# A graph convolution's layer sums: one product of 512 columns, or two of 256 into one accumulator

## What was changed

The low and the high part are multiplied by one strip block in two products of 256 columns, both into columns 0 to 255 of one accumulator. The self loop is a 1 on the diagonal of the count strip's own block, added by GpSimd before the degrees are summed and before the strip is stored; the store moves from the end of a tile's ScalarE stage into the next tile's. The copy of the low sum, the two GpSimd adds and VectorE's add of the two sums go, as does the addition of 1 to the degrees. The check sum of all degrees grows by one per padded node.

```diff
@@ -116,6 +116,7 @@
         iota_row_g = sb(gnn, "iota_row_g", [P, P, WC], F16)
         iota_g = sb(gnn, "iota_g", [P, T, WIN, WC], F16)
         iota_part = sb(gnn, "iota_part", [P, 1])
+        ident_h = sb(gnn, "ident_h", [P, P], F16)
         ones_h = sb(gnn, "ones_h", [P, 1], F16)
         half_tile = sb(gnn, "half_tile", [P, 2, L])
         ones_f = sb(gnn, "ones_f", [P, P])
@@ -227,6 +228,8 @@
                     pool.wait_ge(const_set, 1)
                     g.affine_select(out=ident[:, :], in_=ident[:, :], compare_op=ALU.not_equal, fill=1.0,
                                     base=0, pattern=[[-1, P]], channel_multiplier=1).then_inc(const_set, 1)
+                    pool.wait_ge(const_set, 2)
+                    g.tensor_copy(ident_h[:, :], ident[:, :])
 
                 @block.vector
                 def _(dve):
@@ -457,8 +460,8 @@
         strip_stored = [sem(f"strip_stored{u}") for u in range(2)]
         PAIRS = -(-NG // 2)
         keys_made, src_made, tile_ch, tile_scale = (sem(s) for s in ("keys_made", "src_made", "tile_ch", "tile_scale"))
-        hots_made, win_done, win_out, deg_made, deg_out, base_ch = (
-            sem(s) for s in ("hots_made", "win_done", "win_out", "deg_made", "deg_out", "base_ch"))
+        hots_made, win_done, win_out, deg_made, deg_out, base_ch, loops_added = (
+            sem(s) for s in ("hots_made", "win_done", "win_out", "deg_made", "deg_out", "base_ch", "loops_added"))
         with ExitStack() as ph:
             ev = sb(ph, "ev", [P, 2, WPT, WC, 2])
             key_rel = sb(ph, "key_rel", [P, 2, WPT, WC], F16)
@@ -471,7 +474,6 @@
             win_ps = [ps(ph, f"win_ps{i}", [P, GW, 512]) for i in range(2)]
             xr = sb(ph, "c_xr", [P, 2, D])
             xt = sb(ph, "c_xt", [P, 2, KC, P])
-            deg1 = sb(ph, "deg1", [P, T])
             xt_ps = ps(ph, "c_xt_ps", [P, 512])
             h_ps = ps(ph, "c_h_ps", [P, 512])
             deg_ps = [ps(ph, f"deg_ps{i}", [P, 512]) for i in range(2)]
@@ -514,11 +516,14 @@
                         if is_tile(t):
                             tt = bass.ds(t, 1)
                             pool.wait_ge(deg_out, t + 1)
-                            nc.gpsimd.tensor_tensor(deg1[:, tt], degs[:, tt], ones_f[:, 0:1], ALU.add).then_inc(tile_ch, 1)
-                            pool.wait_ge(tile_ch, 2 * t + 1)
-                            nc.gpsimd.tensor_tensor(dinv[:, tt], deg1[:, tt], neg_half[:, 0:1], ALU.pow).then_inc(tile_ch, 1)
-                            pool.wait_ge(tile_ch, 2 * t + 2)
+                            nc.gpsimd.tensor_tensor(dinv[:, tt], degs[:, tt], neg_half[:, 0:1], ALU.pow).then_inc(tile_ch, 1)
+                            pool.wait_ge(tile_ch, t + 1)
                             nc.gpsimd.tensor_tensor(scale_up[:, 0, tt], dinv[:, tt], sigma[:, 0, 0:1], ALU.mult).then_inc(tile_scale, 1)
+                        t = k - 2
+                        if is_tile(t):
+                            pool.wait_ge(win_out, (t + 1) * NG)
+                            own = strip[:, u, bass.ds(t, 1), :].rearrange("p a d -> p (a d)")
+                            nc.gpsimd.tensor_tensor(own, own, ident_h[:, :], ALU.add).then_inc(loops_added, 1)
                     pipeline(pool, T, 4, 2, stage)
 
                 @block.vector
@@ -570,7 +575,7 @@
                 def _(pe):
                     def degrees(t, u):
 
-                        pe.wait_ge(win_out, (t + 1) * NG)
+                        pe.wait_ge(loops_added, t + 1)
                         if late(t, 2):
                             pe.wait_ge(deg_out, t - 1)
                         for s in range(T):
@@ -617,6 +622,11 @@
 
                 @block.scalar
                 def _(act):
+                    def store(t, u):
+                        act.wait_ge(loops_added, t + 1)
+                        act.dma_start(count_tab[bass.ds(t, 1), :, :].rearrange("a p m -> p (a m)"),
+                                      strip[:, u, :, :].rearrange("p s d -> p (s d)")).then_inc(strip_stored[u], 16)
+
                     def deg_copy(t, u):
                         act.wait_ge(deg_made, t + 1)
                         nc.scalar.activation(degs[:, bass.ds(t, 1)], deg_ps[u][:, 0:1], ACT.Copy).then_inc(deg_out, 1)
@@ -646,6 +656,8 @@
                                         strip[:, u, :, P - part:P],
                                         win_ps[b][:, full, 0:KEYS].rearrange("p (s d) -> p s d", d=WIN)[:, :, 0:part], ACT.Copy)
                                 last.then_inc(win_out, 1)
+                                if g == 2 and is_tile(k - 1) and late(k, 1):
+                                    store(k - 1, 1 - u)
                                 if g == 6 and is_tile(k - 1) and late(k, 1):
                                     deg_copy(k - 1, 1 - u)
                             act.wait_ge(x_turned, k + 1)
@@ -653,10 +665,8 @@
                                 act.wait_ge(prod, k - 1)
                             nc.scalar.activation(xt[:, u, :, :].rearrange("p c n -> p (c n)"), xt_ps[:, 0:D],
                                                  ACT.Copy).then_inc(xt_copied, 1)
-                            act.wait_ge(win_out, (k + 1) * NG)
-                            act.dma_start(count_tab[bass.ds(k, 1), :, :].rearrange("a p m -> p (a m)"),
-                                          strip[:, u, :, :].rearrange("p s d -> p (s d)")).then_inc(strip_stored[u], 16)
                         elif k == T:
+                            store(k - 1, 1 - u)
                             deg_copy(k - 1, 1 - u)
                     pipeline(act, T, 4, 2, stage)
 
@@ -670,7 +680,7 @@
                 def _(dve):
                     nc.vector.tensor_reduce(part_sum[:, :], degs[:, :], AX.X, ALU.add).then_inc(total_made, 1)
                     dve.wait_ge(total_done, 1)
-                    nc.vector.tensor_scalar(flag[:, :], total_ps[0:1, :], float(E), None, ALU.is_equal).then_inc(flag_made, 1)
+                    nc.vector.tensor_scalar(flag[:, :], total_ps[0:1, :], float(E + T * P), None, ALU.is_equal).then_inc(flag_made, 1)
 
                 @block.tensor
                 def _(pe):
@@ -961,8 +971,6 @@
             loads = [len(range(r, T, RING)) for r in range(RING)]
             DEPTH = 4
             with ExitStack() as ph:
-                low = sb(ph, "low", [P, 2, D])
-                own = sb(ph, "own", [P, 2, D])
                 total = sb(ph, "total", [P, 2, D])
                 xr = sb(ph, "xr", [P, 2, D])
                 xt = sb(ph, "xt", [P, 2, KC, P])
@@ -1005,10 +1013,12 @@
 
                                     if first == 0:
                                         pe.wait_ge(c_loaded[r], i * loads[r] * 16 + (k - r) * (16 // RING) + 16)
-                                        await_slot(pe, both, i, k, RING)
+                                        await_slot(pe, biased, i, k, RING)
                                     for s in range(first, end):
-                                        last = nc.tensor.matmul(acc[r][:, :], strips[:, r, s * P:(s + 1) * P],
-                                                                h_ab[i % 2][:, s, :], start=s == 0, stop=s == T - 1)
+                                        for part in range(2):
+                                            last = nc.tensor.matmul(acc[r][:, 0:D], strips[:, r, s * P:(s + 1) * P],
+                                                                    h_ab[i % 2][:, s, part * D:(part + 1) * D],
+                                                                    start=s == 0 and part == 0, stop=s == T - 1 and part == 1)
                                     if end == T:
                                         last.then_inc(strip_done, 1)
 
@@ -1061,10 +1071,6 @@
                                         else:
                                             act.dma_start(x_in[:, r % 2, :], x[bass.ds(k * P, P), :])\
                                                .then_inc(x_in_loaded[r % 2], 16)
-                                    if is_tile(k):
-                                        act.wait_ge(strip_done, i * T + k + 1)
-                                        await_slot(act, both, i, k, 2)
-                                        nc.scalar.activation(low[:, r % 2, :], acc[r][:, D:2 * D], ACT.Copy).then_inc(low_out, 1)
                                     if i == L - 1:
                                         return
                                     t, u, n = k - 1, (r - 1) % 2, i + 1
@@ -1110,10 +1116,8 @@
                                     u = r % 2
                                     if is_tile(k):
                                         g = i * T + k
-                                        dve.wait_ge(own_added, g + 1)
-                                        v.tensor_tensor(total[:, u, :], acc[r][:, 0:D], low[:, u, :], ALU.add).then_inc(both, 1)
-                                        dve.wait_ge(both, g + 1)
```

(15 more changed lines are left out.)

## What the kernel has to compute

```python
# graph half, on layernorm(x): self loops are appended to the edges
row = concatenate([src, arange(n)]); col = concatenate([dst, arange(n)])
deg = segment_sum(ones, col); dinv = rsqrt(deg); norm = dinv[row] * dinv[col]
for i in range(3):
    h = x @ W[i]
    h = segment_sum(h[row] * norm[:, None], col) + b[i]
    x = relu(layernorm(h) * gamma[i] + beta[i])
# scan half, on layernorm(x + graph half)
for _ in range(30):
    h = h + 0.01 * tanh(h)
    h = layernorm(silu(h)) @ W.T + b
```

## Where the time went without the edit

| what | value |
|---|---|
| median of 3 runs (lowest, highest) | 4139.1 us (4132.41, 4142.93) |
| profiled execution: time, span | 4133.44 us, 4131.8 us |
| busy share of the span: TensorE, VectorE, GpSimd, ScalarE | 91%, 57%, 46%, 40% |
| granted TensorE clock, mean | 0.965 |
| count stage, 150 to 750 us: VectorE, TensorE, GpSimd busy | 562.32, 478.48, 385.60 us of 600 |
| second layer sum, 1,365 to 1,920 us: TensorE, VectorE busy | 553.79, 140.84 us of 555 |
| the same: granted TensorE clock | 1.00 |
| third layer sum, 1,945 to 2,455 us: TensorE busy | 508.79 us of 510 |
| TensorE idle ahead of the layer products: on strip loads, on issue | 36.7 us (4 times), 21.1 us (36 times) |

### Profiler output for the unedited kernel

How to read it: one execution, slowest core, us unless ns; L and a number is a source line. 1 busy time by engine, 2 the same in 40 slices (tenths; PEclk the granted TensorE clock), 3 DMA queues, 4 the chain that set the end, 5 groups by cost and what they waited for, 6 DMA issues and landing times. The chain is left out here.

```text
span 4131.8 us, 73676 instructions
## 1 busy us (share of the span) xinstructions
PE 3765.5 (91%) x21504; PEld 2515.9 (61%) x21505; DVE 2371.1 (57%) x6888; ACT 1635.8 (40%) x2438; POOL 1899.7 (46%) x1641
## 2 busy tenths in 40 slices
PE   0388887799999999999999985999999999999999
PEld 0255555444444444444444434888888888888888
DVE  4699999322222222222444437777777777777776
ACT  0366666211111111111000004666666666666665
POOL 1366676211111111111111115777777777777776
PEclk8799999899999999999999997999999999999999
DMA  6244444433332433333444420000000000000001
GB/s 139 52 141 129 144 128 142 164 137 139 140 140 93 172 138 133 135 138 127 169 167 158 162 88 1 0 0 0 0 0 0 0 0 0 0 0 0 0 0 62
DMA packets 176182, 344.80 MB, mean 83 GB/s; under 512 B 121715, under 2 KB 150885, under 8 KB 151040
## 3 DMA queue, kind: packets, MB, share of 16 engines
q1 hardware_dynamic: 144170, 255.31, 18.5%
q10 hardware_dynamic: 19062, 87.47, 5.4%
q0 software_dynamic: 12896, 1.38, 0.7%
HBM read 255.56 MB, written 88.51 MB: 83 GB/s over the span
## 5 line engine op out<-in xcount | busy, mean ns | idle before, releaser
L1481 PE MATMUL h_ps<-w_scan,zt 128*128 128x256 f32 x5880 | 1411.6, 380 | 0.0
L1481 PEld LDWEIGHTS h_ps<-w_scan,zt 128*128 128x128 f32 x5880 | 1055.3, 191 | 108.5
L1010 PE MATMUL acc<-h_split,strips 128*128 128x512 f16 x4802 | 1049.3, 381 | 19.3 <-DMA strips<-count_tab 18.1
L1447 POOL TENSOR_TENSOR h<-h,scan_h 128x1792 f32<-128x1792 f32 x210 | 840.8, 4004 | 18.7 <-ACT h L1375 18.7
L1409 DVE SCALAR_TENSOR_TENSOR scan_h<-h_ps,zrs,b_up 128x256 f32 (+1 forms) x1421 | 621.6, 473 | 391.6 <-PE h_ps L1481 389.3
L1010 PEld LDWEIGHTS acc<-h_split,strips 128*128 128x128 f16 x4802 | 469.9, 98 | 585.9 <-DMA strips<-count_tab 12.8
L1067 ACT ACTIVATE low<-acc 128x256 f32<-128x256 f32 x147 | 56.3, 383 | 1482.7 <-PE acc L1010 1482.7
L1114 DVE TENSOR_TENSOR total<-acc,low 128x256 f32<-128x256 f32 x147 | 62.4, 425 | 869.4 <-POOL low L1165 869.4
L592 PE MATMUL win_ps<-hot_key,hot_src 128*128 128x294 f16 x2156 | 387.6, 316 | 165.9 <-DVE hot_key L563 134.4
L1010 PE MATMUL acc<-state,strips 128*128 128x512 f16 x2401 | 528.4, 380 | 6.9 <-DMA strips<-count_tab 5.7
L1165 POOL TENSOR_TENSOR low<-low,own 128x256 f32<-128x256 f32 x147 | 106.5, 725 | 915.2 <-ACT low L1067 915.2
(11 more groups left out here) (144 smaller groups left out, 2303.8 us busy)
## 6 DMA issues: line engine op xcount, KB each, us to landing
strips<-count_tab SPq DMA_DIRECT2D x147, 1568.0 KB, 6.5
count_tab<-strip ACTq DMA_DIRECT2D x49, 1568.0 KB, 5.4
ev<-key_tab SPq DMA_DIRECT2D x686, 2.0 KB, 1.7
ev<-key_tab POOLq DMA_DIRECT2D x392, 2.0 KB, 1.9
state<-in_x_dram SPq DMA_DIRECT2D x1, 6144.0 KB
x_in<-in_x_dram ACTq DMA_DIRECT2D x48, 128.0 KB, 6.7
out_dram<-scan_h SPq DMA_DIRECT2D x6, 896.0 KB
key_tab<-keys SPq DMA_DIRECT2D x1, 1664.0 KB, 13.2
```

The lines of the kernel that those rows point to most:

```text
L1010: last = nc.tensor.matmul(acc[r][:, :], strips[:, r, s * P:(s + 1) * P], h_ab[i % 2][:, s, :], start=s == 0, stop=s == T - 1)
L1447: nc.gpsimd.tensor_tensor(h2[:, u, :, :], h2[:, u, :, :], scan_h[:, bass.ds((k % G) * TS, TS), :], ALU.add).then_inc(h2_done, 1)
L1481: last = nc.tensor.matmul(h_ps[j][:, a * D:(a + 1) * D], zt[:, u, 4 * j + 2 * a + c, :], w_scan[:, c, :], start=c == 0, stop=c == KC - 1)
```

## Forecast, written ahead of the run

The prediction took TensorE to bound the layer sums, where the change acts. From 4,139 us it added 18 for products and 1 for the count stage, less 1.5 at the tail: about 4,157 us, range 4,134 to 4,195.

## Measured

The kernel needs nearly the same time, 0.49% more.

The changed kernel takes 4,153.92 us, median of 7 runs (4,151.5 to 4,163.46); the kernel before, measured beside it, 4,135.27 us, median of 7 (4,126.88 to 4,142.93). The ratio is 1.0049, 95% interval 1.0035 to 1.0063 (the two medians alone give 1.0045): 0.5% slower, some 19 us.

The account below looks back on a forecast made before the run.

Parts of the forecast that it names:

- The columns stay, the products double, and each further one costs about 2.5 ns, 18 us in all: Layer sums on TensorE: same columns streamed, 7,203 products added, 2.5 ns more per pair of products, 18 us.
- The added weight loads hide: Layer sums on TensorE: 7,203 added weight loads, 25 ns each beside one-column products, should hide behind products of over 100 ns.
- The far end, 10 ns per pair or 70 us: Layer sums: scaling 294 columns in 129 ns gives 113 ns for 256, 10 ns more per pair, some 70 us.
- The removed copy and adds are hidden, and about 1.5 us comes back behind the last strip: ScalarE's copy, GpSimd's and VectorE's adds run beside the next strip's products; exposed only behind the last strip, about 1.5 us back.
- The count stage loses about 1 us at its end: Count stage, paced by VectorE: GpSimd's larger add per tile, with store and degrees behind it, adds 1 us at the end.
- The way out: Layer sums: cost per product follows columns, pair takes 215.7 ns, time 4,138 us; chances 0.10 faster, 0.36 the same.

## Afterwards

### Why the prediction was right

The kernel became slower because TensorE, which sets the pace of the layer sums (inside them it waits for strips for some 11 us in either kernel), pays about 2.5 ns for each product beside the time of its columns, and the change doubled the products from 7,203 to 14,406. Whether the product itself costs it, or the change to the weights that each product has loaded, isn't told apart; a further load without a product cost nothing. Point by point:

- *The columns stay, the products double, and each further one costs about 2.5 ns, 18 us in all.* The mechanism is right, and the size came out. A strip took 10.70 us instead of 10.57, and the layer sums 1,700.8 us instead of 1,682.4: 18.4 us, 2.55 ns for each of 7,203 further products. With only the split put into the old kernel the ratio was 1.0044 (1.0027 to 1.0060), against 1.0049 (1.0035 to 1.0063) for the whole change; with everything but the split it was 1.0001 (0.9991 to 1.0010). How close the size came is in part luck. It was read from the old trace, where two f32 products of 128 columns took 220 ns together and one of 256 columns 217.5, from rows printed to 10 ns, four times the difference. The start times that the trace keeps to the nanosecond put the f32 products of 128 columns 109.0 ns apart and those of 256 columns 216.5 (medians over the layer sums): 1.5 ns per pair, some 11 us in all. That fp16 products would pay what f32 products pay was assumed as well. The Trainium skill, "TensorE: Matmul & The Clock Gate", section "Wait — 56ns, not 53.3ns?", states a fixed cost of about 2.5 ns per matmul at the faster clock, downstream of decode, with 55.6 ns for 128 columns and 215.7 for 512. The traces here agree: 55.8 ns (10.94 us over 196) and 215.7 (10.57 over 49), at a granted clock of 1.00, the 2.4 GHz level, in these strips.
- *The added weight loads hide.* Right. With the loads doubled and the products left alone the kernel took 4,130.36 us against 4,132.34, ratio 1.0001 (0.9991 to 1.0010); a strip took 10.58 us, against 10.57. Behind products of 128 columns they still hid: a product with its load took 55.8 ns there, and no stretch of about 25 ns per load appeared.
- *The far end, 10 ns per pair or 70 us, scaled from products of 294 columns that ran at 129 ns.* It did not come: the pair costs 2.6 ns more than one product. The reading was off, too: 129 ns scale to 112 ns for 256 columns, not to 113, and the row doesn't show 129. Eight of those products span 1.22 us from the first start to the last end, and the last one lasts 0.29 us, so they start 133 ns apart; scaled in the same way that is 116 ns for 256 columns, 16 ns per pair and some 115 us. Even the 70 us would have ended at some 4,208 us, above the range's upper end of 4,195. Those products of the count stage read other operands, so their pace was no price for these; why they take 133 ns wasn't tried.
- *The removed copy and adds are hidden, and about 1.5 us comes back behind the last strip.* Right: from the last product's start to the scan's input it was 28.7 us instead of 30.5, 1.8 us less. The 162.8 us of ScalarE's copy and GpSimd's add that went (56.3 and 106.5), and more, were beside TensorE's products for all tiles but the last.
- *The count stage loses about 1 us at its end.* Not shown. The first layer product started 1.3 us later in the changed kernel, but with the self loops alone it started at 776.5 us, ahead of the 776.8 of the kernel before; over the six kernels profiled that start lies between 774.3 and 778.1 us.
- *The way out, that the cost follows the columns so that a pair takes 215.7 ns.* It took 218.4, and the way out is ruled out by four products of 128 columns in place of one of 512: 10.94 us per strip, where the columns alone would have left 10.57.

The predicted sum was 4,157 us on a base of 4,139; the base itself came out at 4,135.27 in the runs beside the result. The step that was forecast is 17.5 us, the measured one 18.65 between the medians.

### What to carry to other kernels

Where TensorE is the limit, count its products as well as its columns: read the pace as start to start over a whole run of products, and price a cut as the number of further products times the fixed cost that two widths in the same trace show. Read such a cost over many products in a row, here 49 and more: a cost of 2.5 ns doesn't show in a row of two products printed to 10 ns. Work taken off engines that wait for TensorE was worth only the stretch behind its last product, here 1.8 us for all that was removed. The self loop on the diagonal of the counts can be had without cutting the product that feeds on it: that kernel took 4,131.99 us against 4,132.34.

### What the runs showed of the hardware that was not expected

The fixed cost doesn't show at the lower clock. Each of the two later layer sums begins, behind a wait of TensorE of over 5 us for a strip, with some us at a granted clock of 0.50, the 1.2 GHz level. The first products of the second sum there, before and after:

```profile
1354.91 4.43 PE L1010 MATMUL acc<-state,strips 128*128 128x512 f16 x10 [5.74 <-DMA strips<-count_tab]
```

```profile
1361.79 4.42 PE L1019 MATMUL acc<-state,strips 128*128 128x256 f16 x20 [5.76 <-DMA strips<-count_tab]
```

Ten products of 512 columns took 4.43 us and twenty of 256 columns 4.42, and most of them started 427 and 213 ns apart: the cut cost nothing at this level, and the loss was made at a granted clock of 1.00.

GpSimd's add on the strip and VectorE's one-hot operation slow each other. Timelines of the kernel after, VectorE first, then GpSimd:

```profile
400.68 7.46 DVE L568 TENSOR_TENSOR hot_key<-iota_g,key_rel 128x2352 f16<-128x2352 f16 x6
416.52 7.23 DVE L568 TENSOR_TENSOR hot_key<-iota_g,key_rel 128x2352 f16<-128x2352 f16 x6
```

```profile
402.06 1.56 POOL L526 TENSOR_TENSOR strip<-strip,ident_h 128x128 f16 x1
...
412.00 0.42 POOL L526 TENSOR_TENSOR strip<-strip,ident_h 128x128 f16 x1 [1.82 <-ACT strip L655]
```

The add took 1.56 us beside the six one-hot operations, and they 7.46 us; with VectorE idle (409 to 412.9 us, a wait for edges) the add took 0.42 us, and six one-hot operations without an add beside them took 7.23 us. Over 150 to 740 us the mean of a one-hot operation rose from 1,275 to 1,306 ns in the changed kernel; the other kernel with the add, the one with the self loops alone, shows 1,305, and the four without it 1,272 to 1,275. Over 288 operations that is 10.4 us on the engine that sets the pace there. The stage did not get longer by as much: VectorE's waits for edges fell from 40.6 to 35.6 us in the same stretch, and executions scatter by some microseconds. Where the rest went is not settled.

The share of weight loads says little here of how well TensorE is used: it rose from 61% to 78% of the span with the time 0.5% longer, and to 68% with each load issued twice and the time unchanged. The Trainium skill, "Perfetto Trace Analysis", section "Identifying the Most-Contended Engine", names the weight loads' busy share, beside the share of peak arithmetic, as the measure of how near a kernel is to its limit; these runs do not agree for the loads.
